# Leaving out TensorE's products of constants in a two-layer attention and expert kernel

## What was changed

Both helpers and all their calls are taken away; nothing stands in their place, and all waits stay as they were.

```diff
-        def keep_busy(n, b):
-            for _ in range(n):
-                PE.matmul(b[:, 0:3 * D], ident[:, :], wqkv[:, :], start=True, stop=True)
-
-        def keep_warm(n, b):
-            for _ in range(n):
-                PE.matmul(b[:, 0:P], ident[:, :], ident[:, :], start=True, stop=True)
@@ routed experts (twice)
                     experts_of(0)
-                    keep_busy(2, bank[0])
                     PE.wait_ge(*dispatched(4 * TOPK * NG))
-                    keep_busy(2, bank[0])
                     PE.wait_ge(*loaded(0))
@@
                     transposes(2)
-                    keep_warm(3, bank[1])
                     PE.wait_ge(*quad(hr_ready, 1))
@@ dense experts (twice)
-                if first:
-                    keep_warm(9, bank[5])
-                else:
-                    keep_busy(5, bank[5])
                 norm.transposes(0)
-                keep_warm(2, bank[5])
                 if first:
                     PE.wait_ge(*route_loaded(2))
                 FFN0.logits(0, norm)
                 norm.transposes(1)
-                keep_warm(3, bank[5])
@@ first attention
                     if b == 2:
-                        keep_busy(3, bank[7])
                         norm.transposes(NG - 1)
@@
-                keep_busy(4, bank[7])
                 PE.wait_ge(*q_ready(B))
@@ second attention
                 PE.wait_ge(*earlier.all_but_last)
-                keep_busy(10, bank[5])
                 PE.wait_ge(*earlier.back_here[0])
-                keep_busy(9, bank[5])
                 tables = srt.tensor_tables()
                 norm.transposes(0)
@@
                     if b == 0:
                         norm.transposes(1)
-                        keep_busy(3, bank[5])
                     else:
                         srt.norm.transposes(b - 1)
                         srt.tensor_logits(b - 1)
                         if b < LAST:
                             norm.transposes(b + 1)
-                        keep_busy(2, bank[5 - b % 2])
                     turned(b, 0)
```

## The computation

```python
x = x + 0.5 * ffn0(layernorm(x))   # 8 dense experts: silu(x@Wg) * (x@Wu) @ Wd, weighted by a sigmoid router
x = x + attn0(layernorm(x))        # 16 heads of 8, 64 landmarks, softmax1 @ iterative_inv(softmax2) @ (softmax3 @ v)
x = x + 0.5 * ffn0(layernorm(x))
x = x + 0.5 * ffn1(layernorm(x))   # top 4 of 32 experts, and a shared expert of width 512
x = x + attn1(layernorm(x))        # windows of 128 rows, step 64; q, k, v, output projections with bias
x = x + 0.5 * ffn1(layernorm(x))

def iterative_inv(K, n_iter=6):
    V = swapaxes(K, -1, -2) / max(sum(K, axis=-2))
    for _ in range(n_iter):
        KV = K @ V
        V = 0.25 * V @ (13 * I - KV @ (15 * I - KV @ (7 * I - KV)))
    return V
```

## Where the time went without the edit

| | |
|---|---|
| median of 3 runs | 932.07 us (928.89 to 938.49) |
| the profiled execution | 937.76 us, span 936.5 us |
| mean granted TensorE clock | 0.928 of full |
| PE busy | 762.0 us (81%) |
| DVE, POOL, ACT busy | 559.6, 428.1, 413.1 us |
| chain that ended last | PE 37%, issue of transfers 21%, DVE 15%, POOL 11% |

### One profiled run, no edit

The page is one execution under the profiler, slowest core; times in us unless marked ns, Lnnn a source line. Parts: engine busy times, 40 slices in busy tenths (PEclk is TensorE's granted clock), DMA queues, the critical chain, the costliest instruction groups (busy, mean ns, idle before and its releaser), DMA issues.

```text
span 936.5 us, 19352 instructions
## 1 busy us (share of the span) xinstructions
PE 762.0 (81%) x6670; PEld 582.1 (62%) x6670; DVE 559.6 (60%) x1668; ACT 413.1 (44%) x1007; POOL 428.1 (46%) x437
## 2 busy tenths in 40 slices
PE   7889989889999998888997677676888986776740
PEld 6768755579877767767774444453666764454530
DVE  6984676668777668967773333443876642434424
ACT  4657554656245536465413344440554232444420
POOL 4655410026200026376671465666257761546661
PEclk9999997999999989899999899997997997989995
DMA  9999999900000072011111333325011112333326
GB/s 231 216 213 216 218 215 210 197 4 4 4 1 1 1 251 86 1 47 41 44 59 47 108 94 85 93 74 200 1 37 55 53 56 59 82 82 94 88 65 232
DMA packets 118528, 90.45 MB, mean 97 GB/s; under 512 B 12064, under 2 KB 109728, under 8 KB 118432
## 3 DMA queue, kind: packets, MB, share of 16 engines
q1 hardware_dynamic: 107200, 68.90, 32.5%
q0 software_dynamic: 9216, 19.68, 6.1%
q10 hardware_dynamic: 2016, 0.63, 0.3%
HBM read 31.76 MB, written 57.41 MB: 95 GB/s over the span
## 4 chain that ended last, share of the span: by engine, by line
PE 37%; SPq 21%; DVE 15%; POOL 11%; issue 11%; DMA 3%; ACT 3%; DVEq 0%; POOLq 0%; ACTq 0%
SPq L710 17%; POOL sorted_rows L452 8%; PE banks L1844 5%; PE banks L1302 3%; PE banks L1857 3%; PE banks L1903 3%; POOL expert_rows L728 2%; SPq L695 2%; PE banks L176 2%; DVE hT L1215 2%; PE banks L401 2%; PE banks L402 2%; PE banks L403 2%; SPq L709 1%; PE banks L1892 1%
## 5 line engine op out<-in xcount | busy, mean ns | idle before, releaser
L728 POOL DMA_INDIRECT expert_rows<-y,goal x160 | 153.7, 960 | 137.4 <-DVE y L832 60.6
L452 POOL DMA_INDIRECT sorted_rows<-rows_x,row_of x128 | 126.8, 991 | 66.2 <-issue 37.1
L1174 ACT ACTIVATE ys<-banks,wtab 128x128 f32<-128x128 f32 x256 | 73.3, 371 | 64.1 <-PE banks L1302 52.0
L894 PE MATMUL banks<-routed_w,t 128*64 x320 | 86.9, 417 | 7.3 <-DVE t L801 4.1
L894 PE MATMUL banks<-routed_scratch,t 128*64 128x256 f32 x320 | 87.0, 417 | 0.0
L401 PE MATMUL banks<-x_high,w_high 128*128 128x512 f32 x192 | 85.8, 447 | 0.4 <-POOL w_low L1053 0.4
L801 DVE COPY t<-banks 128x512 f32<-128x512 f32 x38 | 26.2, 691 | 97.5 <-PE banks L872 95.3
L1302 PE MATMUL banks<-w,hT 128*128 128x128 f32 x512 | 73.1, 287 | 11.6 <-DVE hT L1215 11.3
L1302 PEld LDWEIGHTS banks<-w,hT 128*128 128x128 f32 x512 | 66.2, 196 | 22.0 <-DVE hT L1215 19.7
L1100 POOL TENSOR_TENSOR x<-ys,x 128x512 f32<-128x512 f32 x43 | 55.1, 1281 | 53.4 <-ACT ys L1174 53.0
L208 POOL TENSOR_TENSOR rstd<-rstd,mhalf 128x4 f32<-128x4 f32 x24 | 25.6, 1066 | 117.2 <-DVE rstd L202 117.0
(11 more groups left out here) (313 smaller groups left out, 1837.2 us busy)
## 6 DMA issues: line engine op xcount, KB each, us to landing
sorted_rows<-zeros SPq DMA_DIRECT2D x32, 1120.0 KB, 17.2
tile<-sorted_rows SPq DMA_DIRECT2D x320, 35.0 KB, 2.0
routed_w<-in_ffn_w SPq DMA_DIRECT2D x8, 768.0 KB, 11.3
w<-in_ffn_w SPq DMA_DIRECT2D x20, 192.0 KB, 5.3
expert_rows<-y,goal POOLq DMA_INDIRECT x160
sorted_rows<-rows_x,row_of POOLq DMA_INDIRECT x128
xnT<-expert_rows SPq DMA_DIRECT2D x2, 1024.0 KB, 5.6
r_home<-expert_rows SPq DMA_DIRECT2D x2, 1024.0 KB, 8.0
```

The costliest lines, as they stand in the source:

```text
L452: POOL.indirect_dma_start(sorted_rows, bass.IndirectOffsetOnAxis(self.row_of[:, g, i:i + 1], 0), rows_x[:, 4 * g + i // TOPK, :], None).th ...
L728: POOL.indirect_dma_start(expert_rows, bass.IndirectOffsetOnAxis(goal[:, 4 * q + i:4 * q + i + 1], 0), y[q % 6][:, i * P:(i + 1) * P], Non ...
L894: last = PE.matmul(pairs(q)[ROWS * h:ROWS * h + ROWS, i, :], t[q % 2][:, rows], weights(q, i, h, slice(0, 2 * P)), start=True, stop=True)
L1174: last = SCL.mul(ys[s % 2][:, j * P:(j + 1) * P], bank[4 + s % 2][:, j * P:(j + 1) * P], wtab[:, t, e:e + 1])
```

## On the chip

Change in run time: +0.88%.

The changed kernel takes 941.56 us (median of 22 runs, 933.81 to 950.17); the kernel before, run beside it, 931.98 us (22 runs, 928.89 to 940.57). The ratio is 1.0088, with a 95% interval of 1.0063 to 1.0113: slower by 0.9%, some 8 us by the ratio (which leaves out the two longest runs of the changed kernel, in a slower state) and 9.6 by the medians.

A forecast was written before the change was run, and what follows sets the result against it. Where the change acts, TensorE or short chains through VectorE, ScalarE and GpSimd were taken as the bound. 932 plus 7.5 for cold starts minus 3.5 for held-up time gave 936 us, range 928 to 947.

The forecast's parts named there:

- the likelier case, within 1%: Whole kernel: time stays within 1% of the kernel before; chance 0.71, against 0.24 for slower and 0.05 for faster.
- Fillers inside a wait free nothing: Most fillers, as in the last attention before the normalised rows arrive (654.56), only fill a wait; removing them saves nothing.
- What the fillers held up, 3 to 4 us: First attention 1.9 us, second dense part about 1, similar hold at fourth projection, tenths elsewhere: 3 to 4 us saved.
- A cold start costs 2 us, at three places: Real products pay about 2 us each at kernel start, 338 and 655; with shorter waits 6 to 9 us.
- Partly at one or two shorter waits: In the attentions, one or two shorter waits also pay part of a cold start, within the 6 to 9 us.
- Routed rows cost little, being paced by the issue of transfers: In the routed rows, paced by the issue of transfers, the lost fillers cost little; no size given.
- The way to the other side, 928 us: Dense work around the waits recovers the clock as early as before; only held-up time returns: 928 us, no separate chance.

## Looking back

### Why the prediction was right in time, and which of its steps were not

**The cause of the measured loss is TensorE's clock in the windowed attention.** Leaving out all products of constants cost 0.9% (1.0063 to 1.0113). With the 28 of the windowed attention alone left out the kernel was 0.75% slower (1.0056 to 1.0095); with those alone put back into the changed kernel 0.23% remained (0.9996 to 1.005). The traces show the mechanism: after an idle TensorE the q, k and v products of batch 0 ran at a granted clock of 0.50 and took 2.07, 1.91 and 2.80 us, where the kernel before had 1.12, 1.02 and 1.72 for q, k and v. The stage took 134.6 us instead of 128.1, 135.7 with its 28 alone left out, and 128.6 with them alone put back. The 45 products outside this stage are worth between nothing and 0.5% together. Of the 8 to 9.6 us lost the stage explains 5 to 6.5; where the rest lies is not shown.

The Trainium skill, "TensorE: Matmul & The Clock Gate", Part 1, "The HAM clock gate", describes a gate on TensorE that passes either half or all of the clock pulses, by how busy the engine was. This case's trace agrees: the same stretch ran at 1.00 in the kernel before and at 0.50 in the changed one.

Point by point:

- **Time and direction.** 936 us was forecast, from 928 to 947, as 4 us of loss; 941.6 was measured. The direction and the range held, the likelier case, within 1%, came, and the loss was about twice the forecast. The term that was too small is that of the shorter waits, below.
- **Fillers inside a wait free nothing.** Right. In the windowed attention the normalised rows came when they came: the first transposes started at 655.83 against 654.97, 0.9 us later, while the stage itself had started 1.0 us later.
- **What the fillers held up, 3 to 4 us.** About right in sum, less so in its parts. In the first attention 1.9 us was named for the eight instructions ahead of the scores, and about as much for those at the fourth projection. The scores came 2.48 us after the last projection instead of 3.57, 1.1 us sooner, and the six instructions ahead of the fourth projection gave 0.8. From the first projection to the scores was 15.49 us in all four profiled kernels that had the fillers there, and 13.61 to 13.62 in all four that had not: that both holds together come to the 1.9 named for one is chance. Before the second dense part the first transposes came 4.96 us after the last output projection's start (330.13 to 335.09) instead of 6.28 (331.69 to 337.97), 1.3 us sooner. But that hold was there in only two of the four profiled kernels with these fillers, where the ten instructions took 5.89 and 5.92 us; in the other two they took 4.58 and 4.65, and the transposes came after 4.97 and 5.04 us, as without fillers. In the last batch of the windowed attention, from its scores to the turned weights took 11.4 us in the kernel before and 8.9 in the changed one, half of it because the wait for the normalised rows between them was 2.13 us and not 3.40.
- **A cold start costs 2 us, at three places.** Near enough at the windowed attention: with only the 19 products ahead of it left out the stage took 130.3 us, 2 us more than the 128.1 and 128.6 with all of them; the scores of batch 0 came 2.3 us later in the stage there, and 3.2 later in the changed kernel. At the start of the kernel it cost less: the first attention began at 104.6 to 105.3 us without fillers and at 103.9 to 104.4 with them, 0.8 us on the mean. Before the second dense part it cost 0 to 1.3 us net: from the last output projection to the transposes of the fourth group was 28.5 us in all four kernels without fillers, 28.5 in the two that the fillers had held up and 27.2 in the other two.
- **"Partly at one or two shorter waits."** This is the term that was sized too small. It was to cover the loop of the windowed attention, where the fillers left waits of 0.6 to 0.8 us. Without them TensorE idles 1.7 to 2.6 us in each batch, and the clock falls in every one of the four. In the changed kernel the values took 2.97, 2.87, 2.68 and 3.26 us instead of 1.83, 1.83, 1.83 and 2.19. With only the loop's 9 products left out the stage took 130.6 us, with them left out beside the 45 outside the stage 132.9, and where the 19 ahead of it were out as well, they made the difference between 130.3 and 135.7, or 130.5 and 134.6. So they are worth 2 to 5.4 us, as much as the cold start or more, and the forecast had 1.5 us for all such waits together.
- **Routed rows cost little, being paced by the issue of transfers.** Not quite. From the last shared product before them to the return of the first rows took 146.4 to 147.8 us in the four kernels with the fillers and 148.4 to 149.2 in the four without, 1.8 us more on the mean, for the first routed stage. For the second routed stage, from the last scatter to the end of the kernel, the means are 165.0 with and 164.7 without, no difference. No run left these fillers out alone, so that the 1.8 us are theirs is not shown.
- **The way to the other side, 928 us, with the clock recovering as early as before.** It did not happen: the clock was at 0.50 in the first six microseconds of the windowed attention's products, where it had been 1.00.

The waits in the loop fit the same page of the Trainium skill, section "HAM oscillation", where waits ahead of each tile let the clock drop so that each tile starts slowly. This case's trace agrees, with four batches of 2.7 to 3.3 us for work of 1.8 to 2.2. What the skill's case lost to waits of 3 to 5 us for transfers is lost here to waits for VectorE, and these are shorter, 1.7 to 2.6 us.

**How sure the sizes are.** The stage's own length is steady with all its fillers (128.1 and 128.6) and without the 19 (130.3 and 130.5); without the 9 it came out as 130.6 and 132.9, without both as 134.6 and 135.7. The wait for the last scatter also landed in 3.57 us in the kernel before and in 2.28 to 2.29 in the others; with it the stage is 131.7 us before, 130.9 with the stage's fillers put back and 136.9 in the changed kernel, so the difference is 5 to 6 us rather than 6.5.

The whole kernel's time moves by several microseconds for another reason as well, the clock elsewhere: a run of the changed kernel of 933.81 us had a mean clock of 0.917 and one of 947.76 us 0.896. The profiled execution of the kernel before was 5.8 us over its median, and its first attention had lost about 6 us to a stretch at half clock, described below. With the loop's 9 products alone put back the time stayed at 942.85 us though the stage was 4.1 us shorter. In its profiled execution 2.4 us of that went in the first attention (213.6 us from its scores to its last output projection, 211.2 in the changed kernel) and 1.9 behind the stage. Why all four of its runs were that long is not explained.

### What to carry to other kernels

In this kernel products of constants in TensorE's waits were worth their place where the work behind the wait is bound by TensorE, as in the windowed attention (6 us of 128). They showed no gain in the second routed stage, which is paced by the issue of transfers, and they cost 1.9 us in the projections of the first attention, where they ran past the end of the wait. Count the short waits inside a loop before the one long wait ahead of it: each of 2 us was followed by about 1 to 2 us lost, and it comes in every pass. Read such an effect from the length of its stage in the traces, since the whole kernel's time scatters by 10 us and more.

### What the runs showed that was not expected

- The clock falls after waits as short as 1.7 to 2.6 us, and not always in the wait. In the changed kernel the turned weights of batches 0 and 1 behind the wait still ran at full speed (1.20 us for seven), and only the values after them were slow (2.97 and 2.87); in batches 2 and 3 both were slow.
- The first attention has a stretch at half clock that the fillers alone do not govern. Here are windows of it (length, TensorE busy, instructions, granted clock, DMA share, GB/s) in three kernels: the one before, the changed one, and the one without the fillers in the windowed attention's loop.

```profile
120.00:135.00 15.00, 12.50 (x124) 1.00 1.12 216
135.00:150.00 15.00, 15.00 (x108) 0.53 1.06 212
```

```profile
120.00:135.00 15.00, 15.00 (x77) 0.54 1.10 213
135.00:150.00 15.00, 12.20 (x153) 1.00 1.04 213
```

```profile
120.00:135.00 15.00, 12.50 (x124) 1.00 1.02 214
135.00:150.00 15.00, 13.57 (x166) 1.00 1.07 211
```

  The first and the third have the same program up to the windowed attention, and one spent nearly 15 us at half clock where the other spent none. From the scores to the last output projection this part took 206.1 and 206.8 us in two of the eight profiled kernels and 211.2 to 213.6 in six. Both of the quick ones had the fillers; of the four without fillers here none was quick, and of the four with them two were. Where the stretch lies speaks for the fillers: without them TensorE waits 1.42 us ahead of the scores, and in three of those four kernels the 15 us from the scores on ran at 0.55 to 0.56, which put the rest back by about 5 us, while in all four with fillers they ran at 1.00. It came later all the same in one kernel of each kind. So the seven products of constants in the first attention may be worth some microseconds in a part of the executions; no run left them out alone, and it is not shown.
